# Rows 4, 5 and 10 to 15 meet features 0 to 7 crosswise instead of rows 8 to 15, one cross unit behind every third plain unit

**Trace summary.** The page is one execution under the profiler, slowest core; times in us unless marked ns, Lnnn a source line. Parts: engine busy times, 40 slices in busy tenths (PEclk is TensorE's granted clock), DMA queues, the critical chain, the costliest instruction groups (busy, mean ns, idle before and its releaser), DMA issues.

```text
span 881.9 us, 14588 instructions
## 1 busy us (share of the span) xinstructions
PE 822.4 (93%) x4160; PEld 294.0 (33%) x4160; DVE 630.6 (72%) x612; ACT 556.4 (63%) x4209; POOL 484.0 (55%) x518
## 2 busy tenths in 40 slices
PE   0268999999999999999999999999999999999977
PEld 0122333333333333333333333333333333333322
DVE  0136889998864579889864579889984469889820
ACT  0000089999910579898921389898931279989941
POOL 6777777777776307777757316777757325500000
PEclk9968999999999999999999999999999999999999
DMA  2134325111111001111101000111101000000000
GB/s 79 51 121 123 82 68 138 28 28 28 29 27 26 12 1 28 28 27 28 27 20 26 10 7 22 29 28 26 29 19 25 12 11 18 20 1 1 1 1 0
DMA packets 22528, 28.37 MB, mean 32 GB/s; under 512 B 10784, under 2 KB 11568, under 8 KB 22448
## 3 DMA queue, kind: packets, MB, share of 16 engines
q0 software_dynamic: 16384, 16.81, 8.4%
q1 hardware_dynamic: 6032, 10.62, 3.9%
q10 hardware_dynamic: 32, 0.01, 0.0%
HBM read 27.40 MB, written 0.01 MB: 31 GB/s over the span
## 4 chain that ended last, share of the span: by engine, by line
PE 73%; ACT 15%; POOL 6%; issue 4%; DVE 2%; DMA 0%; DVEq 0%; POOLq 0%
PE ps_t L387 31%; PE ps_z L416 17%; ACT cross_product L563 13%; PE ps_t L403 10%; PE ps_x L429 8%; POOL octet L319 3%; PE ps_x L438 3%; PE ps_x L347 3%; POOL x_rows L319 2%; DVE product L499 1%; ACT x_sb L544 1%; DVE product L503 1%; ACT h_sb L568 0%; PE ps_x L362 0%; DMA x_rows<-tbl,ids_sb 0%
## 5 line engine op out<-in xcount | busy, mean ns | idle before, releaser
L503 DVE TENSOR_TENSOR product<-ps_t,x_sb 128x1024 f32<-128x1024 f32 x352 | 417.4, 1217 | 132.6 <-PE ps_t L387 132.6
L563 ACT ACTIVATE cross_product<-cross_product 128x64 f32<-128x64 f32 x2048 | 490.0, 244 | 9.1 <-DVE cross_product L515 5.2
L319 POOL DMA_INDIRECT x_rows<-tbl,ids_sb x384 | 362.3, 944 | 238.1 <-DVE extra_sb L485 121.2
L387 PE MATMUL ps_t<-x_sb,k_sb 64*128 64x512 f32 x1536 | 394.0, 622 | 0.7
L563 ACT ACTIVATION_READ_ACCUMULATOR cross_product<-cross_product 128x1 f32 x2048 | 389.0, 190 | 0.0
L387 PEld LDWEIGHTS ps_t<-x_sb,k_sb 64*128 64x128 f32 x1536 | 135.3, 188 | 200.5 <-issue 92.4
L416 PE MATMUL ps_z<-product,selector 128*32 128x512 f32 x1536 | 186.3, 603 | 1.9 <-DVE product L499 1.9
L515 DVE TENSOR_TENSOR cross_product<-ps_t,octet 128x1024 f32<-128x1024 f32 x128 | 155.8, 1217 | 30.6 <-PE ps_t L403 30.6
L319 POOL DMA_INDIRECT octet<-tbl,ids_sb x128 | 121.0, 945 | 42.0 <-issue 38.6
L403 PE MATMUL ps_t<-kc_sb,x_sb 64*128 64x512 f32 x512 | 137.4, 613 | 0.0
L544 ACT COPY x_sb<-ps_x 128x512 f32<-128x512 f32 x64 | 37.3, 582 | 134.6 <-PE ps_x L347 134.6
(11 more groups left out here) (24 smaller groups left out, 83.1 us busy)
## 6 DMA issues: line engine op xcount, KB each, us to landing
k_sb<-kg SPq DMA_DIRECT2D x12, 512.0 KB, 3.8
x_rows<-tbl,ids_sb POOLq DMA_INDIRECT x384, 2.4
octet<-tbl,ids_sb POOLq DMA_INDIRECT x128, 2.4
kc_sb<-kc SPq DMA_DIRECT2D x4, 512.0 KB, 5.1
w_sb<-w SPq DMA_DIRECT2D x1, 1280.0 KB
w_sb<-w SPq DMA_DIRECT2D x1, 512.0 KB
y<-y_sb ACTq DMA_DIRECT2D x16, 0.5 KB
ids_sb<-ids SPq DMA_DIRECT2D x1, 192.0 KB, 4.8
```

Source lines behind the costliest of these rows:

```text
L319: nc.gpsimd.indirect_dma_start(rows[:, t, at:at + D], None, tables[f], bass.IndirectOffsetOnAxis(ap=ids_sb[:, c, n:n + 1], axis=0),).then_ ...
L387: ins = pe.matmul(ps_t[:, bank + side, :], k_sb[rows, u, :], x_sb[rows, (c * ROWS + left // 2) % XSLOTS, :], start=True, stop=True)
L503: ins = dve.tensor_tensor(product[:, v % PSLOTS, :, :], ps_t[:, bank:bank + 2, :], x_sb[:, at:at + 1, :].to_broadcast([P, 2, CHUNK]), ALU. ...
L563: ins = act.activation(terms, terms, ACT.Copy, accum_out=cross_sb[:, t, at:at + 1])
```

**Starting point.**

| | before |
|---|---|
| median of 3 runs | 882.38 us (882.36 to 882.46) |
| profiled execution, its own time | 883.89 us |
| its span | 881.9 us |
| TensorE matmuls busy | 822.4 us (93%) |
| VectorE busy | 630.6 us (72%) |
| ScalarE busy | 556.4 us (63%) |
| GpSimd busy | 484.0 us (55%) |

**Reference program.**

```python
e = stack([tbl_f[ids[:, f]] for f in range(32)], axis=1)     # 2048 x 32 x 64
z = sum(e, axis=-1)                                          # 2048 x 32
xi, xj = e[:, II, :], e[:, JJ, :]                            # II, JJ: all 496 pairs i < j
outer = einsum('bpd,pde,bpe->bp', xi, L0_rec_kernels, xj)    # 2048 x 496
h = concatenate([z, outer, dense_ctx], axis=1)               # 2048 x 544
h = maximum(h @ W_top1 + b_top1, 0.0)                        # 512 wide
h = maximum(h @ W_top2 + b_top2, 0.0)                        # 256 wide
y = h @ W_top3                                               # 2048 x 1
```

**Patch.** The rows that are done crosswise become 4, 5 and 10 to 15 (before: 8 to 15), so rows 8 and 9 are done with plain units against all the rows before them, and row 4 has no plain unit of its own and row 5 two. The counts stay at 96 plain and 32 cross units a chunk. Cross unit n comes behind plain unit 3n (before: 20 + 2.35n, and in chunk 0 33 + 1.93n), in chunk 0 not before its row's own first unit. The turns of rows 6 to 12 are placed earlier, the cross matrices are loaded with other blocks, and cross_sb has two buffers. Shown without the hunks that only rename the row index.

```diff
--- before.py
+++ after.py
@@ -26,18 +26,19 @@
 
 OCTET = 8
 OROWS = OCTET // 2
-CROSS_FROM = 8
-CROSS = (ROWS - CROSS_FROM) * TILES
+CROSS_ROWS = (4, 5, 10, 11, 12, 13, 14, 15)
+NCROSS = len(CROSS_ROWS)
+CROSS = NCROSS * TILES
 
 
 
 
 UNITS = [(m, a) for r in range(0, ROWS, 2) for m, n in ((r, r), (r + 1, r + 2))
-         for a in range(OROWS if m >= CROSS_FROM else 0, n)]
+         for a in range(OROWS if m in CROSS_ROWS else 0, n)]
 NU = len(UNITS)
 KBLOCK = 8
 KBLOCKS = NU // KBLOCK
-CBLOCKS = (ROWS - CROSS_FROM) // 2
+CBLOCKS = NCROSS // 2
 GSLOTS = 3
 TSLOTS = 3
 PSLOTS = 7
@@ -60,7 +61,7 @@
 TOWER_AT = {-1: ("extra",), 0: ("cross turn",), 1: ("h1", 0), 2: ("h1", 1), 3: ("h1", 2), 4: ("h1", 3),
             5: ("h2", 0), 6: ("h2", 1), 7: ("y",)}
 
-TURN_AT = {6: 5, 7: 9, 8: 14, 9: 23, 10: 33, 11: 37, 12: 42, 13: 46, 14: 54, 15: 58,
+TURN_AT = {6: 0, 7: 3, 8: 7, 9: 12, 10: 20, 11: 26, 12: 36, 13: 46, 14: 54, 15: 58,
            16: 66, 17: 70, 18: 74, 19: 78, 20: 82, 21: 86}
 
 
@@ -80,8 +81,7 @@
 
 def cross_at(c, n):
 
-    m = CROSS_FROM + n // TILES
-    return max(row_start(m), 33 + 1.93 * n) if c == 0 else 20 + 2.35 * n
+    return max(row_start(CROSS_ROWS[n // TILES]), 3 * n) if c == 0 else 3 * n
 
 
 def last_plain(m):
@@ -115,7 +115,7 @@
             return False
         if turned >= XSLOTS:
             old_c, old_m = divmod(turned - XSLOTS, ROWS)
-            return (g, u) > (old_c, last_plain(old_m) + 1) and (old_m < CROSS_FROM or g > old_c)
+            return (g, u) > (old_c, last_plain(old_m) + 1) and (old_m < OROWS or g > old_c)
         return True
 
     def tower(k):
@@ -140,7 +140,7 @@
         n = 0
         for u, (m, a) in enumerate(UNITS):
             if c == 0 and turned < ROWS:
-                first = OROWS if m >= CROSS_FROM else 0
+                first = OROWS if m in CROSS_ROWS else 0
                 if a == (max(first, m - 3) if m < TURN_EARLY else first):
                     turn()
             while turned <= c * ROWS + m:
@@ -153,7 +153,7 @@
             if u < 32 and u % 4 == 0 and order[-1][0] == "unit" and may_turn(c, u):
                 turn()
             if n < CROSS and u >= cross_at(c, n):
-                while turned <= c * ROWS + CROSS_FROM + n // TILES:
+                while turned <= c * ROWS + CROSS_ROWS[n // TILES]:
                     turn()
                 order.append(("cross", c * CROSS + n))
                 users += 1
...
@@ -200,7 +200,7 @@
         octet = sb("octet", [P, 2, TILES, OCTET * D])
         x_rows = sb("x_rows", [P, GSLOTS, TILES, 2 * D])
         k_sb = sb("k_sb", [P, NU, P])
-        kc_sb = sb("kc_sb", [P, ROWS - CROSS_FROM, OCTET * D])
+        kc_sb = sb("kc_sb", [P, NCROSS, OCTET * D])
         product = sb("product", [P, PSLOTS, 2, CHUNK])
         cross_product = sb("cross_product", [P, CSLOTS, 2, CHUNK])
         w1_sb = sb("w1_sb", [P, ZBANKS, H1])
...
@@ -291,8 +291,8 @@
             for b in range(2, KBLOCKS):
                 sp.wait_ge(aux_filled, AUX[("turn", b)] + 1)
                 load_k(b)
-                if b >= 3 and b - 3 < CBLOCKS:
-                    load_kc(b - 3)
+                if b == 2 or b in (7, 8, 9):
+                    load_kc(max(0, b - 6))
             sp.dma_start(w1_sb[:], w1.rearrange("(k p) n -> p k n", p=P)).then_inc(weights_in, 16)
             sp.dma_start(w2_sb[:], w2.rearrange("(k p) n -> p k n", p=P)).then_inc(weights_in, 16)
             sp.dma_start(columns_sb[:], columns).then_inc(weights_in, 16)
@@ -359,7 +359,7 @@
                 pe.wait_ge(cross_summed, 2 * CROSS * (c + 1))
                 aux_free(("cross turn", c))
                 for t in range(TILES):
-                    ins = pe.transpose(ps_x[:, t * P:(t + 1) * P], cross_sb[:, t, :], ident[:])
+                    ins = pe.transpose(ps_x[:, t * P:(t + 1) * P], cross_sb[:, c % 2, t, :], ident[:])
                 ins.then_inc(aux_filled, 1)
 
             def slot_free(user):
@@ -391,18 +391,19 @@
 
             def stage1_cross(v):
                 c, n = divmod(v, CROSS)
-                m, t = CROSS_FROM + n // TILES, n % TILES
+                at, t = divmod(n, TILES)
+                m = CROSS_ROWS[at]
                 slot_free(("cross", v))
                 if t == 0:
                     pe.wait_ge(aux_emptied, AUX[("turn", c * ROWS + m)] + 1)
-                    if c == 0 and (m - CROSS_FROM) % 2 == 0:
-                        pe.wait_ge(kc_loaded[(m - CROSS_FROM) // 2], 16)
+                    if c == 0 and at % 2 == 0:
+                        pe.wait_ge(kc_loaded[at // 2], 16)
                 bank = 2 * SLOT[("cross", v)]
                 for side in range(2):
                     rows = slice(side * D, side * D + D)
                     ins = pe.matmul(ps_t[:, bank + side, :],
                                     x_sb[rows, (c * ROWS + m) % XSLOTS, t * P:(t + 1) * P],
-                                    kc_sb[rows, m - CROSS_FROM, :], start=True, stop=True)
+                                    kc_sb[rows, at, :], start=True, stop=True)
                 ins.then_inc(cross_ready, 1)
 
             def stage2(k):
...
@@ -553,14 +554,14 @@
 
             def sum_cross(v, half):
                 c, n = divmod(v, CROSS)
-                m, t = n // TILES, n % TILES
+                m, t = divmod(n, TILES)
                 act.wait_ge(cross_product_ready, v + 1)
-                if n == 0 and half == 0 and c > 0:
-                    act.wait_ge(aux_filled, AUX[("cross turn", c - 1)] + 1)
+                if n == 0 and half == 0 and c >= 2:
+                    act.wait_ge(aux_filled, AUX[("cross turn", c - 2)] + 1)
                 for f in range(OCTET):
                     terms = cross_product[:, v % CSLOTS, half, f * D:(f + 1) * D]
                     at = (2 * m + half) * OCTET + f
-                    ins = act.activation(terms, terms, ACT.Copy, accum_out=cross_sb[:, t, at:at + 1])
+                    ins = act.activation(terms, terms, ACT.Copy, accum_out=cross_sb[:, c % 2, t, at:at + 1])
                 ins.then_inc(cross_summed, 1)
 
             def relu(event, out, bias):
...
```

More of the change, by code:

```diff
@@ L186, in unit_before @@
     c, m = divmod(g, ROWS)
-    return c * NU + last_plain(m), (c * CROSS + (m - CROSS_FROM + 1) * TILES - 1 if m >= CROSS_FROM else None)
+    return c * NU + last_plain(m), (c * CROSS + (CROSS_ROWS.index(m) + 1) * TILES - 1 if m in CROSS_ROWS else None)
 def program(nc, ids, dense, tables, kg, kc, w1, w2, columns, y):
@@ L217, in program @@
         extra_sb = sb("extra_sb", [P, 2, TILES, P])
-        cross_sb = sb("cross_sb", [P, TILES, P])
+        cross_sb = sb("cross_sb", [P, 2, TILES, P])
         y_sb = sb("y_sb", [P, P])
@@ L491, in multiply @@
                 dve.wait_ge(t_ready, v + 1)
-                if a == (OROWS if m >= CROSS_FROM else 0):
+                if a == (OROWS if m in CROSS_ROWS else 0):
                     dve.wait_ge(aux_emptied, AUX[("turn", c * ROWS + m)] + 1)
@@ L628 @@
                     w1_rows[row + half] = w1[FEATURES + pair_index(j, i)]
-    kc = np.zeros((2, D, ROWS - CROSS_FROM, OCTET, D), k.dtype)
-    for m in range(CROSS_FROM, ROWS):
+    kc = np.zeros((2, D, NCROSS, OCTET, D), k.dtype)
+    for at, m in enumerate(CROSS_ROWS):
         for side in range(2):
@@ L634 @@
                 n = pair_index(f, 2 * m + side)
-                kc[side, :, m - CROSS_FROM, f] = k[n].T
-                w1_rows[CROSS_BANK * P + (2 * (m - CROSS_FROM) + side) * OCTET + f] = w1[FEATURES + n]
+                kc[side, :, at, f] = k[n].T
+                w1_rows[CROSS_BANK * P + (2 * at + side) * OCTET + f] = w1[FEATURES + n]
     extra = EXTRA_BANK * P
@@ L648 @@
         "kg": kg.reshape(P, NU * P),
-        "kc": kc.reshape(P, (ROWS - CROSS_FROM) * OCTET * D),
+        "kc": kc.reshape(P, NCROSS * OCTET * D),
         "w1": w1_rows,
```

**Predicted.** TensorE was taken to bound every chunk but the first, where gathers and then ScalarE bind. Minus 1 to 2 us in chunk 0 and plus 3 us in later chunks, with small waits, gave 883 us, range 877 to 889.

**After the run.** The edit hardly moved the run time (+0.35%).

| | before | after |
|---|---|---|
| median | 882.38 us (882.35 to 883.35, 6 runs) | 885.74 us (883.98 to 886.63, 6 runs) |
| ratio | | 1.0035 (95% interval 1.0022 to 1.0048) |
| profiled execution, its own time | 883.89 us | 883.98 us |
| its span | 881.9 us | 882.2 us |
| TensorE matmuls busy | 822.4 us | 817.2 us |

The change makes the kernel 3.4 us slower. The profiled execution after is the fastest of its six, and the profiled one before took 1.5 us more than its median. So the two spans, 0.3 us apart, understate the change, and the medians are used for its size. The granted clock from 40 to 60 us, 1.00 after and 0.61 before, does not explain this: TensorE's 26 matmul instructions there were busy 9.69 and 9.75 us.

The account below looks back on a forecast made before the run.

Parts of the forecast that it names:

- The start of chunk 0: Chunk 0, until row 6 lands at 75.6 us: less plain work done, leaving TensorE about 161 us instead of 157.
- the slow clock: Start of chunk 0, TensorE partly at half clock: 3 us lost in the old order's sum to 236 us.
- ScalarE's limit in the old chunk 0: Old chunk 0, up to 242 us: ScalarE's cross sums cost some 5 us, a limit the new order removes.
- The crowding of cross units: Chunk 0, rows 10 to 12: four cross units in a row give back a microsecond or so of stall.
- The later chunks: Chunks 1 to 3: TensorE has no idle time to win by spreading cross units; forced turns lose 3 us in all.
- forced turn of row 10: Chunks 1 to 3, at unit 24: TensorE waits for the turned row's copy, about 1 us each, 3 in all.

**Why the prediction's time held, and why most of its terms did not.**

The main cause of the slowdown: in chunk 0 the new order puts the cross units of rows 10 to 12 four in a row (one behind each of four plain units), so that ScalarE, which sums their products, falls behind from 139 to 200 us. Its copy of a turned row then comes late, and TensorE, which needs that copy done before it may turn the next row, stands still for 3.1 us. In a kernel with the same order of chunk 0 the granted clock then stood at 0.50 from 200 to 202 us, which cost 1.4 us more. With the 24 cross units of rows 10 to 15 spread evenly in chunk 0 and all else kept, the kernel took 881.04 us instead of 885.74. With half of ScalarE's sums of chunk 0 left out it took 880.21. With only that one wait taken away and the crowding kept it took 883.81, and gave back about 0.9 us in each later chunk.

Point by point, as the prediction had it:

- **The start of chunk 0 (predicted about 4 us lost to thinner plain work before the rows arrive): right in sign, too large.** TensorE's waits for gathered rows grew from 7.9 to 9.8 us. With ScalarE's sums halved in both orders, the new was 0.8 us faster than the old (880.21 against 880.97); taking off the 2.0 us that the later chunks give, this leaves an estimate of 1.2 us lost. The traces of these two kernels give more: chunk 1 begins at 236.41 against 233.32 us, and 0.6 of these 3.1 us are a turn that the new order has moved ahead of that point. So the size is open between 1.2 and 2.5 us. The sum took all work left at 75.6 us as full price and set a fixed 3 us for the slow clock in both.
- **ScalarE's limit in the old chunk 0 (predicted 5 us, which the change would free): too large.** The 5 us are the distance from 236 us, where TensorE's work was summed to end, to 241. But 241 is where ScalarE's last sums end. TensorE began the units of chunk 1 at 234.59, with one burst of chunk 0 (1.85 us) still to do, so it was near its sum. The chain ran through ScalarE for 120 us, and ScalarE was busy 61.00 of 61 us from 139 to 200, but TensorE was busy 60.99 there too. Two engines were level, and ScalarE held TensorE up once, for 1.5 us near 243 us. Halving the sums gained about 1.5 us.
- **The crowding of cross units (predicted "a microsecond or so of stall"): the term that failed most.** It was (with the clock behind the wait) 4.7 us by the evenly spaced kernel and 5.5 us by the halved sums. The prediction took ScalarE's limit as gone, since eight cross units run ahead of row 8, and gave no working for the stall. By its own prices four cross units in a row take ScalarE 15.3 us, and TensorE, with the four plain units between them, an estimated 9.5. It did not look at what the copies of turned rows must wait for: they stand in the same queue, behind all sums that the order has put before them, and the turn of row 15 is followed by the next turn after one plain unit and one burst. Nor did it look at the clock behind such a wait. With that next turn moved away and the crowding kept, the kernel took 883.81 us, and TensorE's idle time from 139 to 200 us fell from 3.45 to 0.41 us.
- **The later chunks (predicted nothing to win, as TensorE was busy 202.78 of 203 us, and 3 us lost to a forced turn): the loss was right, the first half wrong.** With the forced turn of row 10 moved forward in the evenly spaced kernel, it took 878.20 us instead of 881.04, so the forced turn costs 2.8 us. But the new pace of the later chunks as a whole is worth 2.0 us, since with the old pace put back the kernel took 887.71 us. So spreading the cross units wins about 4.8 us there, an estimate that adds the two, since they were measured on different kernels. A TensorE that the profile calls busy all the time was not at its best. The trace shows where most of it lay. In chunk 2 of the kernel before, 13 plain or cross units have a matmul that starts 0.59 or 0.66 us behind the one before it, instead of 0.42; in the evenly spaced kernel with the turn moved there are six. Beyond 0.42 us these come to 2.4 and 1.1 us, and the two chunks differ by 1.6 us. At each of them the weight load had waited for a multiply on VectorE, which frees the slot of ps_t. The other 0.3 us were not looked for, and no run tested these waits by themselves.

Taken from these runs, 1.2 lost at the start, less 1.5 freed, plus 5.5 of crowding, less 2.0 from the later chunks is 3.2 us, where 3.3 to 3.4 were measured. This checks nothing, because the 1.2 is what is left over from the same medians.

The prediction's own sum was also off by a little: 239 to 240 us and a microsecond of stall, against 241 before, is 0 to 1 us less in chunk 0, and it wrote 1 to 2. With 3 us lost in the later chunks it put the time 0.6 us above the old one. The measured 885.74 lies within its range and on the side that it held likeliest. That is luck more than a right reading of chunk 0: the four terms were off by 1.5 to almost 5 us each, and their errors partly cancelled.

The Trainium skill, "TensorE: Matmul & The Clock Gate", section "Step-by-step: what each phase is for", states that matmuls stay in program order and that only weight loads are pulled ahead. The trace agrees: for 3.06 us the transposes waited for ps_x, and the cross matmuls behind them, which went out right after at 200.23, did not pass them, though VectorE had finished its last multiply at 197.0 us and was idle from 197.6.

The Trainium skill, "ScalarE: Activation LUTs", section "What ACT_TABLE_LOAD costs", gives 186 ns plus 0.833 ns an element for an activation with immediate scale and bias, from which 64 elements are an estimate of 239 ns. The trace agrees: these sums have a mean of 244 ns. In a row, a sum and the read of its accumulator together go by in 0.239 us (80 pairs in 19.10 us).

**What to carry to other kernels.**

When work of a slow consumer is moved, compare its rate with its producer's in each short stretch, not over the chunk, and list what else stands in the consumer's queue: here a copy of 0.58 us behind crowded sums cost TensorE 3.1 us, and in one trace 1.4 us more by the clock behind it. Spacing that work evenly, and turning a row a unit or two before the unit that reads it, brought the changed kernel from 885.74 to 878.20 us. A chain that runs through an engine for 120 us does not say that this engine costs 120 us or even 5: look whether the next engine had any idle time under it.

**What the runs showed that was not expected.**

- TensorE was busy 202.78 of 203 us in a later chunk, and with the same instructions in another order, evenly spaced and with the forced turn moved, the distance from first layer to first layer fell from 202.73 to 201.14 us (458.75 to 659.89). The busy time hid short waits for a slot, which show at the weight loads. One of them in the kernel before:

```profile
520.43 0.30 PEld L387 LDWEIGHTS ps_t<-x_sb,k_sb 64*128 64x128 f32 x4 [0.90 <-DVE product L499]
```

- The granted clock in the sparse start differs from execution to execution: 1.00 from 40 to 60 us in the profile after, 0.61 in that before, with the same 26 matmul instructions in the window. It moved the time little. Of the 38 executions of the kernel before beside the experiments, the seven with a mean granted clock of 0.997 or more have a median of 882.39 us, the 17 with 0.991 or less one of 882.55.
- The clock behind the long wait in chunk 0 may matter more. The times of the changed kernel spread over 2.65 us, those of the evenly spaced one with the turn moved, which has no such wait, over 0.06 us. The second is from four executions, and a trace shows the fall in one kernel only, so this link is likely and not shown.
